# Scores of both units of a tile at once in four row tiles, and the subtraction directly behind the maximum

## The chip, the core and the metric

The kernel runs on one core of a Trainium2 chip. TensorE multiplies, VectorE, ScalarE and GpSimd work on elements, SyncE (SP) issues DMAs. Each engine works through its own list of instructions in order and waits on semaphores. The metric is the device time of one execution in microseconds; the time before is the median of 3 runs, 1131.77 us (1130.36 to 1134.24).

## The reference

Two cross-attention layers with 16 heads of 32, over 4 x 2048 rows of 512 and a context of 4 x 77 rows. What is computed:

```
xn, fn = layernorm(x), layernorm(ctx)            # with gamma and beta
q, k, v = xn @ Wq, fn @ Wk, fn @ Wv              # 16 heads of 32
x1 = x + softmax(q @ k.T / sqrt(32)) @ v         # layer 0
Q, K, V = x1 @ W1q.T + bq, ctx @ W1k.T + bk, ctx @ W1v.T + bv
c = softmax(Q @ K.T / sqrt(32)) @ V              # layer 1
result = layernorm(c @ Wo.T + bo + x1) * g + b
```

## The kernel before

Keys and values are made first. Then the 8192 rows go through in 16 blocks of 512, each of 4 tiles of 128 rows. A tile has two units in each layer: unit u = 2 * tile + half works on 8 of the 16 heads, 8 x 77 = 616 scores a row. A round m does layer 0 of block m and layer 1 of block m - 1, 8 steps each; below (a, b) is step b of layer a. Every engine has its own `round_` with the order of its work, written by hand; the tables `plan`, `plan_16` and `plan_17` (L89 to L96) say which "items" TensorE makes in which step, one at place 0 and one at place 1. Items are turns of a tile (zT, xT, cT: four transposes on TensorE), projections of queries (qa for layer 0, qb for layer 1: 12 matmuls of 512 columns) and the output projection (wo, also 12). The items use three banks of PSUM in turn, so an item waits until the low part of the third item before it has been taken (`s_low`, L760 to L762).

A unit goes this way. TensorE makes its scores (`make_scores`, L801), VectorE finds the maximum of each head (`find_top`, L1145) and subtracts it (`subtract_top`, L1151), ScalarE takes the exponential twice, once into the high part in f16 and once in f32 (`exponent`, L947), GpSimd makes the low part (`low_part`, L601), SP turns both with DMA transposes (`turn`, L452), TensorE weighs the values (`weigh_values`, L824, 15 matmuls, called heads below), and VectorE inverts the denominators (`invert`, L1163) and scales (`norm_heads`, L1168).

In step u TensorE makes the scores of unit u + 2, the items of the step (that of place 0 in the middle of the projection, where place 1 is one; `midway`, L678 to L683 and L793), and the heads of unit u - 1. VectorE in step u finds the maximum of unit u + 1, takes the low part of the place-0 item of the step before (`take_low`, L1111), subtracts for unit u + 1, inverts for unit u - 2, takes the low part of the place-1 item, scales unit u - 2 and, in some steps, makes statistics (L1179). The scores stand in four banks of PSUM: two halves, by the unit's parity, of two banks. Those of unit n are written when the subtraction of unit n - 2 is done. The scores of 4 heads at a time are made in two row tiles of 64 rows: 2 heads each, against keys that are laid out block by block with zeros between, so that one matmul has 154 columns.

Of the kernel before, what the change touches and what calls it, by code (L numbers as in the profile page):

```python
# [13 lines left out]
P = 128  # L14
# [27 lines left out]
def build(nc, x, ctx_in, ctxT_in, wq0, wk0, wv0, gx, bx, gf, bf, w1T, bq1, bk1, bv1, woT, bo, lng, lnb, out):  # L42
# [127 lines left out]
    with ctx:  # L170
# [154 lines left out]
        def by_rows(a):  # L325

            return a.rearrange("p (r g c) -> p r g c", r=2, g=2)

        def by_heads(a):

            return a.rearrange("p (g r c) -> p r g c", r=2, g=2)
# [359 lines left out]
        def _(pe):  # L691
# [109 lines left out]
            def make_scores(layer, b, u):  # L801

                t, half = u // 2, u % 2
                n = unit(layer, b, u)
                if u < 2:
                    pe.wait_ge(s_low, MISC.done("qb" if layer else "qa", 2 * u + 1, b))
                    if u == 0:
                        pe.wait_ge(s_k[layer], (b // PER_BATCH) * (16 * GH) + 16 * GH)
                if not is_int(n, 2):
                    pe.wait_ge(s_sub, n - 2)  # L810
                elif u == 1:
                    pe.wait_ge(s_bq1, 1)
                q = qT[layer]
                for g in range(2):
                    for n, (i, j) in enumerate(((HI, HI), (HI, LO), (LO, HI))):
                        for r in range(2):
                            rows, cs = slice(r * 64, (r + 1) * 64), slice(r * 2 * C, (r + 1) * 2 * C)
                            mm = pe.matmul(scores[:, half, r, g * 2 * C:(g + 1) * 2 * C],  # L818
                                           q[i][rows, 2 * half + g, t * P:(t + 1) * P],
                                           k_now[layer][rows, j, 2 * half + g, cs], start=(n == 0), stop=(n == 2),  # L820
                                           skip_group_check=True)
                mm.then_inc(s_scores, 1)
# [19 lines left out]
            def round_(m, odd):  # L842
                for layer in range(2):
                    for u in range(UNITS):
                        last, after_next = (unit_at(m, layer, u + i) for i in (-1, 2))
                        if after_next:
                            make_scores(*after_next)
                        do_misc(m, odd, layer, u, 1, midway=lambda: do_misc(m, odd, layer, u, 0))
                        if is_int(m, -1) and (layer, u) == (1, 3):
                            second_query_bias()  # L850
                        if last:
                            weigh_values(*last)
# [149 lines left out]
        def _(dve):  # L1002
# [138 lines left out]
            def seen_scores(u):  # L1141
                return scores[:, u % 2, :, 0:GK].rearrange("p g (h c) -> p g h c", c=C), \
# [139 lines left out]
```

## Time and profile before

| | |
|---|---|
| median of 3 runs | 1131.77 us (1130.36 to 1134.24) |
| profiled execution | 1124.84 us, span 1123.1 us |
| mean granted clock of TensorE | 0.974 |
| busy share of the span | TensorE 90%, VectorE 80%, GpSimd 64%, ScalarE 56% |
| matmuls | 10256, of them 3072 for scores |

The span reaches from the first to the last instruction. The granted clock is the share of 2.4 GHz that TensorE was given; it has two levels, 1.0 and 0.5. Matmuls overlap, so a matmul's duration is longer than what it adds; the distance of two starts tells more.

### The profile page before, as it was taken

The numbers are of one execution on the slowest core, as the hardware profiler recorded it, in microseconds if no ns is written. First come the engines' busy times: TensorE is split into PE (matmuls) and PEld (weight loads), VectorE is DVE, ScalarE is ACT, GpSimd is POOL, SyncE is SP. The second block draws the span as 40 slices with busy tenths as digits, with TensorE's granted clock in tenths as the row PEclk, the third lists the DMA queues.
The fourth block names the chain that finished last, engine by engine and source line by source line (L and its number), as shares of the span: only waits on it lengthen the run. The fifth ranks groups of instructions, "written<-read, shape, count | busy, mean of one in ns | idle before, by whom it ended". The sixth has DMA issues, their size and how long they took to land.

```text
span 1123.1 us, 27304 instructions
## 1 busy us (share of the span) xinstructions
PE 1014.7 (90%) x10256; PEld 803.9 (72%) x10256; DVE 893.8 (80%) x1860; ACT 632.3 (56%) x991; POOL 721.9 (64%) x977
## 2 busy tenths in 40 slices
PE   5985989999899999999899999999999999998875
PEld 4764767777677777777677777777777777776763
DVE  5856688888888888888788888888888888888675
ACT  3535556566565656566566656566565566564441
POOL 4206354776767685876757686776768686857664
PEclk9978999999999999999899999999999999999997
DMA  7646476675758687775847586685947587665532
GB/s 268 211 124 145 98 153 125 126 161 109 176 106 168 106 175 129 135 153 112 172 94 169 109 170 134 130 158 110 175 106 164 110 179 128 126 122 107 106 79 81
DMA packets 394403, 154.75 MB, mean 138 GB/s; under 512 B 362733, under 2 KB 363245, under 8 KB 394273
## 3 DMA queue, kind: packets, MB, share of 16 engines
q1 hardware_dynamic: 394273, 153.02, 65.1%
q8 instruction: 82, 1.34, 0.5%
q14 instruction: 48, 0.39, 0.1%
HBM read 29.69 MB, written 21.32 MB: 45 GB/s over the span
## 4 chain that ended last, share of the span: by engine, by line
PE 70%; DVE 10%; DMA 6%; ACT 5%; issue 4%; POOL 3%; SPq 1%; POOLq 0%; DVEq 0%; ACTq 0%
PE misc L685 34%; PE misc L796 15%; PE heads_out L836 8%; PE scores L818 7%; DMA probT<-part 6%; PE misc L782 4%; DVE prob L1157 2%; ACT part L954 1%; DVE xT L1129 1%; ACT prob L955 1%; DVE top L1149 1%; ACT xT L937 1%; DVE zc L1119 1%; DVE stat L1134 1%; DVE cT L1129 1%
## 5 line engine op out<-in xcount | busy, mean ns | idle before, releaser
L608 POOL TENSOR_TENSOR part<-prob,part 128x616 f16<-128x616 f32 x256 | 337.4, 1318 | 295.2 <-ACT prob L955 284.7
L685 PE MATMUL misc<-xT,w_q 128*128 128x512 f32 x1536 | 399.0, 406 | 4.9 <-DVE xT L1129 4.9
L685 PEld LDWEIGHTS misc<-xT,w_q 128*128 128x128 f32 x1536 | 278.5, 189 | 74.3 <-DVE xT L1129 5.7
L954 ACT ACTIVATE part<-prob 128x616 f16<-128x616 f32 x256 | 182.7, 714 | 192.8 <-DVE prob L1157 139.9
L836 PEld LDWEIGHTS heads_out<-v_now,probT 128*128 128x128 f16 x3840 | 159.5, 99 | 113.5 <-issue 62.1
L836 PE MATMUL heads_out<-v_now,probT 128*128 128x66 f16 (+1 forms) x3840 | 188.4, 202 | 52.5 <-DVE zc L1175 22.3
L796 PE MATMUL misc<-w_o,cT 128*128 128x512 f32 x768 | 210.8, 415 | 18.5 <-DVE cT L1129 9.2
L1157 DVE TENSOR_TENSOR prob<-scores,top 128x616 f32<-128x616 f32 x256 | 203.4, 795 | 8.1 <-POOL part L608 3.5
L935 ACT ACTIVATE q_all<-misc,cols 128x512 f16<-128x512 f32 x128 | 88.1, 688 | 204.3 <-PE misc L685 204.2
L1149 DVE TENSOR_REDUCE top<-scores 128x8 f32<-128x616 f32 x256 | 199.3, 779 | 0.7 <-PE scores L818 0.6
L955 ACT ACTIVATE prob<-prob 128x616 f32<-128x616 f32 x256 | 180.1, 703 | 0.0
L796 PEld LDWEIGHTS misc<-w_o,cT 128*128 128x128 f32 x768 | 140.3, 194 | 53.7 <-DVE cT L1129 12.5
L818 PE MATMUL scores<-k_now,q_all 64*128 64x154 f16 x3072 | 149.8, 231 | 4.3 <-DVE prob L1157 4.3
L1166 DVE RECIPROCAL rden<-heads_out 128x8 f32<-128x8 f32 x256 | 52.0, 203 | 103.2 <-PE heads_out L836 103.1
L818 PEld LDWEIGHTS scores<-k_now,q_all 64*128 64x128 f16 x3072 | 100.0, 95 | 20.4 <-DVE prob L1157 5.4
L1129 DVE TENSOR_TENSOR xT<-misc,xT 128x512 fp32r<-128x512 f32 x128 | 85.7, 671 | 30.7 <-ACT xT L937 28.9
L1126 DVE SCALAR_TENSOR_TENSOR q_all<-misc,cols,q_all 128x512 f16<-128x512 f32 x128 | 95.6, 747 | 17.0 <-ACT q_all L935 17.0
L586 POOL TENSOR_TENSOR x<-x,xin 128x512 f32<-128x512 f32 x64 | 82.1, 1283 | 7.9 <-DVE x L1175 7.9
L599 POOL TENSOR_TENSOR zc<-zc,rows_bc 128x512 f32<-128x512 f32 x61 | 78.3, 1284 | 4.8
L597 POOL TENSOR_TENSOR zc<-zc,rows_bc 128x512 f32<-128x512 f32 x61 | 78.4, 1285 | 4.4 <-ACT zc L944 4.4
L937 ACT ACTIVATE xT<-misc 128x512 fp32r<-128x512 f32 x128 | 74.5, 584 | 8.2 <-PE misc L782 8.2
L544 POOL TENSOR_TENSOR rstd<-rstd,minus_half 128x1 f32<-128x1 f32 (+1 forms) x129 | 72.4, 561 | 10.1
(89 smaller groups left out, 911.5 us busy)
## 6 DMA issues: line engine op xcount, KB each, us to landing
xnew<-x SPq DMA_DIRECT2D x64, 256.0 KB, 3.1
xin<-xnew SPq DMA_DIRECT2D x64, 256.0 KB, 2.6
result<-zc SPq DMA_DIRECT2D x64, 256.0 KB, 3.3
probT<-part SPq DMA_TRANSPOSE x512, 2.7
value_images<-v_now SPq DMA_DIRECT2D x2, 1584.0 KB, 7.8
v_now<-value_images SPq DMA_DIRECT2D x8, 396.0 KB, 3.7
x<-w_turned SPq DMA_DIRECT2D x3, 1024.0 KB, 7.9
k_now<-k_all SPq DMA_DIRECT2D x32, 38.5 KB, 2.2
```

The lines of the kernel that those rows point to most:

```text
L608: pool.tensor_tensor(by_heads(parts[LO][u % 2][:, 0:UK]), by_rows(prob[u % 2]), by_heads(parts[HI][u % 2][:, 0:UK]), ALU.subtract).then_in ...
L685: mm = pe.matmul(dst, w[a][:, k, g * P:(g + 1) * P], act[b][:, k, :], start=(n == 0), stop=(n == 3 * KC - 1))
L796: mm = pe.matmul(bank, cT[i][:, k, t * P:(t + 1) * P], w_o[j][:, k, :], start=(n == 0), stop=(n == 3 * KC - 1))
L818: mm = pe.matmul(scores[:, half, r, g * 2 * C:(g + 1) * 2 * C], q[i][rows, 2 * half + g, t * P:(t + 1) * P], k_now[layer][rows, j, 2 * hal ...
L836: mm = pe.matmul(y[:, h0 * VW:h1 * VW], probT[i][u % TURNS][:, c, :], vnow(layer, j, half, s, h1 - h0), start=(c == 0 and i == HI and j == ...
L935: act.activation(dst, src, ACT.Identity, bias=cols[:, bias_col[kind], t:t + 1]).then_inc(s_high, 1)
L954: act.activation(by_heads(parts[HI][u % 2][:, 0:UK]), by_rows(p), ACT.Exp).then_inc(s_phigh, 1)
L955: act.activation(p, p, ACT.Exp).then_inc(s_exp, 1)
L1126: dve.scalar_tensor_tensor(dst, src, cols[:, bias_col[kind], t:t + 1], high, ALU.add, ALU.subtract).then_inc(s_low, 1)
L1129: dve.tensor_tensor(dst, src, high.bitcast(F32), ALU.subtract).then_inc(s_low, 1)
L1149: dve.tensor_reduce(mx, s, AX.X, ALU.max).then_inc(s_top, 1)
L1157: dve.tensor_tensor(prob[u % 2].rearrange("p (g h c) -> p g h c", g=2, c=C), s, mx.unsqueeze(3).to_broadcast([P, 2, GH, C]), ALU.subtract) ...
```

## The change

`make_scores` is called in every second step, for both units of a tile. It makes 4 heads at a time in four row tiles of 32 rows, one head each, with 77 columns: 48 matmuls for a tile in place of 24 of 154 columns. Row tile r writes bank r. It waits until both units of the tile before have been subtracted, and reports both of its units at its end. It is called in the middle of the step's projection, behind the place-0 item; where the place-1 item is a turn or there is none, behind the items. In the steps between, heads are followed directly by the items. VectorE subtracts directly behind the maximum, and takes the low part of the place-0 item after that. The views of scores, maxima and probabilities change from two pieces to four, with runs of 77 where the heads are put in order.

```diff
-            return a.rearrange("p (r g c) -> p r g c", r=2, g=2)
+            return a.rearrange("p (r g c) -> p r g c", r=GH, g=2)
...
-            return a.rearrange("p (g r c) -> p r g c", r=2, g=2)
+            return a.rearrange("p (g r c) -> p r g c", r=GH, g=2)
...
-                t, half = u // 2, u % 2
+                t = u // 2
                 n = unit(layer, b, u)
-                if u < 2:
-                    pe.wait_ge(s_low, MISC.done("qb" if layer else "qa", 2 * u + 1, b))
-                    if u == 0:
-                        pe.wait_ge(s_k[layer], (b // PER_BATCH) * (16 * GH) + 16 * GH)
-                if not is_int(n, 2):
-                    pe.wait_ge(s_sub, n - 2)
-                elif u == 1:
+                if u == 0:
+                    pe.wait_ge(s_low, MISC.done("qb" if layer else "qa", 3, b))
+                    pe.wait_ge(s_k[layer], (b // PER_BATCH) * (16 * GH) + 16 * GH)
+                if is_int(n, 1):
                     pe.wait_ge(s_bq1, 1)
+                else:
+                    pe.wait_ge(s_sub, n - 1)
                 q = qT[layer]
-                for g in range(2):
-                    for n, (i, j) in enumerate(((HI, HI), (HI, LO), (LO, HI))):
-                        for r in range(2):
-                            rows, cs = slice(r * 64, (r + 1) * 64), slice(r * 2 * C, (r + 1) * 2 * C)
-                            mm = pe.matmul(scores[:, half, r, g * 2 * C:(g + 1) * 2 * C],
-                                           q[i][rows, 2 * half + g, t * P:(t + 1) * P],
-                                           k_now[layer][rows, j, 2 * half + g, cs], start=(n == 0), stop=(n == 2),
-                                           skip_group_check=True)
-                mm.then_inc(s_scores, 1)
+                for half in range(2):
+                    for g in range(2):
+                        f = 2 * half + g
+                        for n, (i, j) in enumerate(((HI, HI), (HI, LO), (LO, HI))):
+                            for r in range(GH):
+                                rows = slice(r * HD, (r + 1) * HD)
+                                mm = pe.matmul(key_bank(r)[:, f * C:(f + 1) * C], q[i][rows, f, t * P:(t + 1) * P],
+                                               k_now[layer][rows, j, f, r * C:(r + 1) * C], start=(n == 0),
+                                               stop=(n == 2), skip_group_check=True)
+                mm.then_inc(s_scores, 2)
...
-                        if after_next:
-                            make_scores(*after_next)
-                        do_misc(m, odd, layer, u, 1, midway=lambda: do_misc(m, odd, layer, u, 0))
+                        pair = after_next if u % 2 == 0 else None
+                        main = item_at(m, layer, u, 1)
+                        inside = main is not None and main[0] not in targets
+
+                        def between():
+                            do_misc(m, odd, layer, u, 0)
+                            if pair and inside:
+                                make_scores(*pair)
+
+                        do_misc(m, odd, layer, u, 1, midway=between)
                         if is_int(m, -1) and (layer, u) == (1, 3):
                             second_query_bias()
+                        if pair and not inside:
+                            make_scores(*pair)
...
-                return scores[:, u % 2, :, 0:GK].rearrange("p g (h c) -> p g h c", c=C), \
-                    top[:, u % 2, :].rearrange("p (g h) -> p g h", g=2)
+                half = u % 2
+                banks = scores[:].rearrange("p a b c -> p (a b) c")[:, :, half * 2 * C:(half + 1) * 2 * C]
+                return banks.rearrange("p r (g c) -> p r g c", c=C), \
+                    top[:, half, :].rearrange("p (r g) -> p r g", g=2)
...
-                        take_low(item_at(*step_before(m, layer, u), 0), odd)
                         if ahead:
                             subtract_top(*ahead)
+                        take_low(item_at(*step_before(m, layer, u), 0), odd)
```

## Rows read from the trace of the kernel before

**Rows 1.** The page: busy us (share) xinstructions; shares of the chain.

```profile
PE 1014.7 (90%) x10256; PEld 803.9 (72%) x10256; DVE 893.8 (80%) x1860; ACT 632.3 (56%) x991; POOL 721.9 (64%) x977
...
PE 70%; DVE 10%; DMA 6%; ACT 5%; issue 4%; POOL 3%; SPq 1%; POOLq 0%; DVEq 0%; ACTq 0%
```

**Rows 2.** Groups of instructions: busy us, mean ns | idle before, releaser.

```profile
L1157 DVE TENSOR_TENSOR prob<-scores,top 128x616 f32<-128x616 f32 x256 | 203.4, 795 | 8.1 <-POOL part L608 3.5
...
L954 ACT ACTIVATE part<-prob 128x616 f16<-128x616 f32 x256 | 182.7, 714 | 192.8 <-DVE prob L1157 139.9 <-DMA probT<-part 50.9
...
L818 PE MATMUL scores<-k_now,q_all 64*128 64x154 f16 x3072 | 149.8, 231 | 4.3 <-DVE prob L1157 4.3
```

**Rows 3.** Timeline of PE, steps (0,1) to (0,4): start, us, what.

```profile
507.51 3.06 PE L685 MATMUL misc<-xT,w_q 128*128 128x512 f32 x12
510.41 0.73 PE L836 MATMUL heads_out<-v_now,probT 128*128 128x66 f16 x15
511.07 0.57 PE L818 MATMUL scores<-k_now,q_all 64*128 64x154 f16 x12
511.57 1.65 PE L796 MATMUL misc<-w_o,cT 128*128 128x512 f32 x6
513.06 0.60 PE L782 MATMUL misc<-ident,zn 128*128 128x128 f32 x4
...
514.90 0.73 PE L836 MATMUL heads_out<-v_now,probT 128*128 128x66 f16 x15
...
517.00 0.71 PE L836 MATMUL heads_out<-v_now,probT 128*128 128x66 f16 x15
...
518.92 0.96 PE L796 MATMUL misc<-w_o,cT 128*128 128x512 f32 x3 [0.71 <-DVE xT L1129]
```

**Rows 4.** Timeline from 506.99 to 507.01: a block's first pair.

```profile
507.00 0.24 PE L818 MATMUL scores<-k_now,q_all 64*128 64x154 f16 x2
```

**Rows 5.** Timeline of PE at the end: heads directly before a projection.

```profile
1106.75 0.73 PE L836 MATMUL heads_out<-v_now,probT 128*128 128x66 f16 x15
1107.32 1.63 PE L796 MATMUL misc<-w_o,cT 128*128 128x512 f32 x6
```

**Rows 6.** Timeline of DVE, steps (0,2) to (0,4).

```profile
511.17 0.21 DVE L1166 RECIPROCAL rden<-heads_out 128x8 f32<-128x8 f32 x1 [1.30 <-PE heads_out L836]
...
513.15 0.77 DVE L1149 TENSOR_REDUCE top<-scores 128x8 f32<-128x616 f32 x1
514.33 0.69 DVE L1129 TENSOR_TENSOR xT<-misc,xT 128x512 fp32r<-128x512 f32 x1 [0.42 <-ACT xT L937]
...
518.19 0.68 DVE L1129 TENSOR_TENSOR xT<-misc,xT 128x512 fp32r<-128x512 f32 x1
```

**Rows 7.** Windows: length, busy us (x) by engine, PEclk, DMA share, GB/s.

```profile
554.25:618.99 64.74, 61.71 (x624) 48.68 (x625) 52.55 (x113) 37.72 (x60) 44.73 (x62) 0.96 0.65 138
618.99:680.98 61.99, 59.26 (x624) 46.98 (x625) 52.54 (x113) 37.72 (x60) 44.72 (x62) 1.00 0.73 145
...
546.00:552.80 6.80, 3.75 (x64) 2.97 (x58) 5.20 (x11) 3.78 (x8) 2.86 (x6) 1.00 0.97 191
552.80:559.60 6.80, 6.34 (x30) 4.54 (x27) 3.90 (x7) 3.17 (x7) 5.62 (x8) 0.50 0.91 209
```

**Rows 8.** Timeline of PE where the clock fell.

```profile
552.18 0.71 PE L836 MATMUL heads_out<-v_now,probT 128*128 128x66 f16 x15 [1.88 <-DMA probT<-part]
```

**Rows 9.** Timeline of PE, steps (1,1) to (1,3), a round earlier.

```profile
480.43 0.73 PE L836 MATMUL heads_out<-v_now,probT 128*128 128x66 f16 x15
...
485.50 0.72 PE L836 MATMUL heads_out<-v_now,probT 128*128 128x66 f16 x15 [1.17 <-DVE zc L1175]
```

**Rows 10.** Timeline of DVE, steps (1,3) and (1,5) of that round.

```profile
482.35 0.79 DVE L1149 TENSOR_REDUCE top<-scores 128x8 f32<-128x616 f32 x1
...
489.54 0.69 DVE L1129 TENSOR_TENSOR cT<-misc,cT 128x512 fp32r<-128x512 f32 x1 [0.85 <-ACT cT L937]
```

**Rows 11.** The chain of waits over that stretch.

```profile
482.30 5.38 DMA probT<-part
```

More of the change, by code:

```diff
@@ L1156, in subtract_top @@
                     dve.wait_ge(s_plow, n - 2)
-                dve.tensor_tensor(prob[u % 2].rearrange("p (g h c) -> p g h c", g=2, c=C), s,
-                                  mx.unsqueeze(3).to_broadcast([P, 2, GH, C]),
+                dve.tensor_tensor(prob[u % 2].rearrange("p (r g c) -> p r g c", g=2, c=C), s,
+                                  mx.unsqueeze(3).to_broadcast([P, GH, 2, C]),
                                   ALU.subtract).then_inc(s_sub, 1)
```

## The prediction

> **What bounds the kernel now.** I read the page first: TensorE is busy 90% of the span, and the chain of waits runs over TensorE for 70%, over VectorE for 10% and over DMA for 6% [rows 1]. So TensorE's work is the first limit, but a third of the chain is something else, and the question is where. For that I went through one steady round (16 steps, layer by layer, four tiles of two units each) in the timelines of TensorE and VectorE. (a, b) below is step b of the loop for layer a.
>
> The reader is to see three kinds of stretch. From the projection of step (1,5) to that of (0,2), and again over (0,6) to (1,1), TensorE runs without a gap and VectorE waits for it, as the 1.30 us before the reciprocal show [rows 6]. From (0,2) to (0,5) VectorE is the busy one: TensorE stood still before the projection of (0,4) until the low part of zT1 was made (its heads began at 517.00, the projection at 518.92) [rows 3, 6]. And over (1,2) to (1,4), where there are only turns, a chain of DMA transposes sets the time: one of 5.38 us, then ScalarE, then the low part of cT0, which ends at 490.23; the projection of (1,5) needs it and follows 0.15 later, some 9.95 us after the heads at 480.43 [rows 9 to 11]. An undisturbed round lasts 61.99 us [rows 7].
>
> **What leaves TensorE.** A block of scores is now 12 matmuls once a step: heads start at 510.41, scores at 511.07, projection at 511.57; heads followed directly by a projection take 0.57 [rows 3, 5]. So the block takes 0.66 + 0.50 - 0.57 = 0.59 us, rounded 0.6 for a first interval in the projection that may be a little longer behind it. The two matmuls of a pair start together: both lie within 0.24 us though one takes 0.23 [rows 2, 4]; six pairs stretch over 0.57 - 0.23 = 0.34 us from first to last start [rows 3], 0.068 a pair, which is 154 columns at 2.4 GHz (0.064) and a little. The rest of 0.59, about 0.19, is the change of row tiling in and out.
>
> **What comes.** 48 matmuls of 77 columns once in two steps, in 12 groups of four. Not shown in the trace, so bounded: if four start together as two do, a group takes 77 columns, 0.035 us, and the block 12 x 0.035 = 0.42 plus 0.19 for the change = 0.61. If every matmul costs what one costs now in the mean (0.34 / 11 = 0.031 us), it is 48 x 0.031 = 1.49 plus 0.19 = 1.68. I take the low end, since the pair's two starts are not 0.031 apart; both stay for the range. In the middle of a projection the block opens the projection's pipeline a second time: heads to projection loses no more than the one 128-column load, and the second half has to load again, which I put at 0.11 (a plain projection is 2.90 for 12 matmuls, its half with entry 1.49 [rows 3], so 2 x 1.49 - 2.90 = 0.08, rounded up). The block inside costs 0.72. Per tile: 2 x 0.6 out, 0.72 in, -0.48 us of TensorE; over 128 tiles -61 us if all of it were on the path.
>
> **Where it lies on the path**, by round:
> (1,5) to (0,2), TensorE-bound: five blocks out (3.0), two in (1.44): -1.6 us. VectorE keeps up: its 1.30 us of idling take the later start of every second maximum.
> (0,2) to (0,4): this is the step on which the forecast rests. The maximum for unit (0,4) now waits for a block in the middle of the projection of (0,2). From the heads' start at 510.41 that is 0.57 to the projection, 1.49 to the turns inside (511.57 to 513.06), 0.43 for them (3.33 with, 2.90 without), 0.10 + 0.39 to the block's last matmul, 0.25 until it is seen: 3.23. VectorE would be free for it at 513.15, 2.74 after those heads [rows 3, 6]. So 0.5 later. Then the swap: the low part of zT1 comes behind the subtraction instead of ahead of it, 0.71 (0.80 less the overlap). What the swap gives back here is the 0.42 that VectorE now waits for the high part of zT0. From the reciprocal at 511.17 to the end of that low part (518.19 + 0.68) it takes 7.70 now [rows 6]; after, 7.70 - 0.42 + 0.71 + 0.50 = 8.5. The projection of (0,4) needs this low part for its bank, so it begins 9.3 after the heads of step (0,1), where it is 8.5 now (510.41 to 518.92). TensorE would be ready at 7.0: 0.57 to the projection, 3.33 + 0.72 for it, 0.57 for heads, 0.9 for eight turns, 0.3 for the scaling that the next heads wait for, 0.57 for them. So it idles 2.3 us in one piece, where the gap now is 1.0. From projection (0,2) to projection (0,4) it is 7.35 now and 9.3 - 0.57 = 8.75 after: +1.4. Nearly all that the first stretch won is gone. Queued behind the waiting projection are the score block of the tile after next and the heads of (0,3), so VectorE idles in turn (1.7 us) until the block is there.
> (0,4) to the heads of (1,0): five blocks out, three in, -0.84; the projection of (0,5) waits 0.3 for the low part of zT2 which the same swap has delayed: -0.5.
> (1,2) to (1,4): four blocks leave a chain that they are not on. The maximum for (1,4) began 1.92 after the heads at 480.43 [rows 9, 10]; now the block stands behind eight turns and is seen at 2.25: +0.33. VectorE has no idle time before the low part of cT0 but 0.85 us directly ahead of it [rows 10], and the subtraction moved ahead fills just that. So the +0.33 arrives at the projection of (1,5). +0.35.
> Sum: -1.6 + 1.4 - 0.5 + 0.35 = -0.35 us a round, for 14 rounds' worth -5 us. Filling and emptying of the pipeline have few projections and wait for DMA transposes; nothing there.
>
> The other edits: the maximum and subtraction read the same 616 elements in four pieces instead of two, and the high part is written in runs of 77 instead of 154. The subtraction takes 795 ns in the mean, the exponential with its permuted write 714 [rows 2]. I take no change; the far end, 5% on each, would be 0.04 us a unit on VectorE, 5 us in all where it is bound. No DMA is added or moved; the transposes on SP come when the exponentials do.
>
> **The clock.** The granted clock is the second term. Between 546.00 and 552.80 TensorE was busy 3.75 of 6.80 us, with 1.88 us of waiting for a transpose just ahead of the heads at 552.18; from 552.80 it ran at 0.50, that is 1.2 GHz, for 6.80 us [rows 7, 8]. The round that follows took 64.74 us against 61.99 [rows 7]. After the change two places in each round look like that one or worse: 2.3 us idle behind turns and one set of heads before (0,4), and over 2 us between turns and heads in (1,3), where the gap is 1.17 now [rows 9] and grows by the 0.35 and by the score block that leaves. A fall costs half of the time it lasts if it lies on projections, 1.7 to 3.4 us, and little among the turns. I take 1.6 us as the mean and 12 rounds in which one such fall is met: +19 us.
>
> Profiled time 1124.84 (span 1123.1 and 1.7 around it); the median of the runs is 1131.77, 6.9 above. 1131.8 - 5 + 19 = 1146 us.
>
> **Rivals.**
> B, the walk holds but the clock stays: 1131.8 - 5 = 1127. For it: a gap of this kind is needed to make the clock fall, and the undisturbed rounds with 1.0 us gaps kept 1.00. Against: the gaps more than double. Chance 0.20, 1119 to 1135.
> C, faster by much: VectorE's order isn't the limit that I make it, and the saving arrives in the two long TensorE-bound stretches and in half of the third: 12 of 16 steps, 12 x 0.24 = 2.9 us a round, 40 us, less up to 15 if (0,4) still waits: 1090 to 1117, say 1100. For it: the chain is 70% TensorE. Against: the low part of zT1 stands where the sum above has it. Chance 0.22.
> D, the four row tiles don't run together: each matmul costs its own 0.031. The block then costs 1.68 + 0.11 against 1.2 for the two that go: +0.6 us a tile where TensorE is bound, and every maximum behind a block is later by 1.1 more: +60 to +90, 1190 to 1220; with groups as slow as pairs are (0.068), +0.4 a tile on TensorE against C's saving, about 1165. From 0.08 us a group on nothing is saved. Against: the common start of a pair. Chance 0.11. The Trainium skill (TensorE: Matmul & The Clock Gate, "Wait — 56ns, not 53.3ns?") says that matmuls never start less than about 25 ns apart, however few columns they have. An estimate by that page would be 48 x 25 ns = 1.2 us for the columns, near the dear end. The pair that starts within 0.01 us [rows 4] speaks against applying it across row tiles.
> A, my forecast: 0.42, own range 1136 to 1162. The remaining 0.05 is the finer pieces making VectorE or GpSimd slower, 1135 to 1150.
>
> A difference of 0.3% (3.4 us) is about what a measurement of this kernel can tell from none. Faster than that: C and half of B, 0.32. Within, the other half of B and some of A's low side: 0.13. Slower: A, D and the rest, 0.55. Range for 8 in 10: 1098 to 1172.
>
> **What would show it.** The score block as x48 with last start 0.4 us after the first (D: over 0.7). Blocks gone between heads and projection in odd steps. TensorE's idle time before the projection of (0,4) above 2 us, released by VectorE's low part; a maximum of every second unit released by the score block. Granted clock below 0.974 with more stretches at 0.50, each behind such a gap. If the idle time before (0,4) is under 1 us, the walk is wrong and C holds; if it is there and the clock stays near 0.97, B.

## The result and the profile after

The changed kernel takes 1177.84 us in the median of 4 runs (1175.82 to 1179.30), the kernel before beside it 1131.07: a ratio of 1.0434, interval 1.0404 to 1.0464. It is slower by 47 us. The forecast was 1146 with a range up to 1172: the right side, and 32 us too little. The profiled executions took 1175.82 and 1124.84 us and so lie 51 us apart; what is read from traces below adds up to that. Of the runs below, one kernel (e5u_start_unswap) was profiled in an execution of a slower kind, 1160.32 us beside three of 1140 to 1150, so its median is taken from those three and its values from the trace stand in brackets.

The page of the profile after: busy time by engine, the granted clock in 40 slices of the span (tenths), the shares of the chain of waits, and two groups (busy us, mean ns | idle before, releaser).

```profile
span 1174.1 us, 33416 instructions
PE 1009.6 (86%) x13328; PEld 796.1 (68%) x13328; DVE 906.2 (77%) x1860; ACT 634.0 (54%) x991; POOL 721.6 (61%) x977
PEclk9975989989899999989899999989899999999888
...
PE 64%; DVE 19%; POOL 5%; DMA 4%; issue 4%; ACT 2%; SPq 2%; POOLq 0%; DVEq 0%; ACTq 0%
...
L1160 DVE TENSOR_REDUCE top<-scores 128x8 f32<-128x616 f32 x256 | 201.9, 789 | 106.5 <-PE scores L819 106.4
...
L819 PE MATMUL scores<-k_now,q_all 32*128 32x77 f16 x6144 | 87.7, 209 | 8.3 <-DVE prob L1168 7.7
```

Against [rows 1] VectorE has gone from 10% of the chain to 19%, and TensorE's busy share has fallen though the span grew. The maximum, which hardly waited for scores before, now waits 106 us. The clock row dips again and again to 8 in the middle, where that of before has a single 8 among its 9s. The mean granted clock is 0.914 against 0.974.

TensorE's timeline of the changed kernel over steps (0,1) to (0,7) (start, us, what; in brackets the idle time before and what ended it), the part that answers to [rows 3]:

```profile
665.11 3.05 PE L685 MATMUL misc<-xT,w_q 128*128 128x512 f32 x12
668.00 0.73 PE L836 MATMUL heads_out<-v_now,probT 128*128 128x66 f16 x15
668.56 1.63 PE L796 MATMUL misc<-w_o,cT 128*128 128x512 f32 x6
670.03 0.60 PE L782 MATMUL misc<-ident,zn 128*128 128x128 f32 x4
670.56 0.60 PE L819 MATMUL scores<-k_now,q_all 32*128 32x77 f16 x48
671.09 1.67 PE L796 MATMUL misc<-w_o,cT 128*128 128x512 f32 x6
672.61 0.73 PE L836 MATMUL heads_out<-v_now,probT 128*128 128x66 f16 x15
...
674.61 0.72 PE L836 MATMUL heads_out<-v_now,probT 128*128 128x66 f16 x15 [0.35 <-DVE x L1186]
677.55 2.66 PE L796 MATMUL misc<-w_o,cT 128*128 128x512 f32 x6 [2.21 <-DVE xT L1138]
...
684.06 1.67 PE L796 MATMUL misc<-w_o,cT 128*128 128x512 f32 x6 [0.20 <-DVE xT L1138]
...
688.09 1.62 PE L685 MATMUL misc<-xT,w_q 128*128 128x512 f32 x6
689.64 0.60 PE L819 MATMUL scores<-k_now,q_all 32*128 32x77 f16 x48
690.17 1.66 PE L685 MATMUL misc<-xT,w_q 128*128 128x512 f32 x6
691.68 0.73 PE L836 MATMUL heads_out<-v_now,probT 128*128 128x66 f16 x15
692.24 3.05 PE L685 MATMUL misc<-xT,w_q 128*128 128x512 f32 x12
695.13 0.73 PE L836 MATMUL heads_out<-v_now,probT 128*128 128x66 f16 x15
695.69 1.65 PE L685 MATMUL misc<-xT,w_q 128*128 128x512 f32 x6
```

The 48 matmuls of a block have their first and last start 0.41 us apart (they stretch over 0.60, and the last of them takes 0.19). Two projections with all that stands between them, 688.09 to 695.69, take 7.60 us, where they took 8.1. From the projection of (0,2) to that of (0,4) it is 677.55 - 668.56 = 8.99 us, 7.35 before. And the six matmuls at 677.55 stretch over 2.66 us, where the same six took 1.65.

VectorE's timeline around that gap, against [rows 6]:

```profile
675.29 0.77 DVE L1160 TENSOR_REDUCE top<-scores 128x8 f32<-128x616 f32 x1
676.09 0.80 DVE L1168 TENSOR_TENSOR prob<-scores,top 128x616 f32<-128x616 f32 x1
676.81 0.68 DVE L1138 TENSOR_TENSOR xT<-misc,xT 128x512 fp32r<-128x512 f32 x1
...
681.77 0.80 DVE L1160 TENSOR_REDUCE top<-scores 128x8 f32<-128x616 f32 x1 [3.28 <-PE scores L819]
```

The low part of zT1 comes behind the subtraction and ends at 677.49; 0.06 later the projection begins. Then VectorE waits 3.28 us for a block that stands in the middle of this very projection.

Windows of the changed kernel (length, busy us by engine in the order PE, PEld, DVE, ACT, POOL, granted clock, DMA), against [rows 7]:

```profile
674.40:677.80 3.40, 0.98 (x16) 0.86 (x17) 3.32 (x9) 1.77 (x4) 3.11 (x6) 1.00 0.46 86
677.80:681.20 3.40, 3.40 (x26) 2.44 (x29) 0.69 (x2) 1.32 (x3) 2.91 (x6) 0.51 0.84 212
705.10:708.50 3.40, 1.19 (x24) 0.95 (x21) 3.37 (x7) 3.40 (x6) 2.02 (x3) 1.00 1.39 193
708.50:711.90 3.40, 3.40 (x72) 2.95 (x69) 2.22 (x6) 1.33 (x3) 1.98 (x5) 0.52 0.76 187
649.01:714.26 65.25, 58.62 (x817) 46.11 (x817) 53.34 (x113) 37.87 (x62) 44.37 (x59) 0.95 0.78 141
```

Behind each of the two gaps of this round the clock fell to 1.2 GHz. In the gap before (0,4) TensorE had been busy 0.98 us of 3.40, in that of (1,3) 1.19 us. Over the 13 steady rounds 12 of the 30 falls lie behind the first of these gaps and 12 behind the second. The other 6 lie behind a third, of 1.4 to 1.9 us, between the heads of (1,4) and the projection of (1,5), which waits there for VectorE's low part of cT0.

For all comparisons below a round is cut at five places of TensorE's timeline: (a) projection (1,5) to projection (0,2), (b) to projection (0,4), (c) to projection (0,5), (d) to the heads in (1,1), (e) to the next projection (1,5). A clean round is one in which the clock never fell, the shortest of its kind, and its values stand in columns (a) to (e); the mean is over the 13 steady rounds. The last two columns add up the stretches at half clock that begin between 150 and 1050 us of the profiled execution.

| kernel, us | (a) | (b) | (c) | (d) | (e) | clean round | mean round | half clock | stretches |
|---|---|---|---|---|---|---|---|---|---|
| before | 21.2 | 7.35 | 4.51 | 19.54 | 9.32 | 61.93 | 62.78 | 17 | 3 |
| after | 19.6 | 8.97 | 4.97 | 18.69 | 10.27 | (62.5) | 66.31 | 116 | 30 |

The changed kernel has no clean round. The values of its row are the least of each stretch over its rounds; they add up to 62.5. The first filling experiment below, with the same order of work, has a clean round, and it takes 62.48. Stretch (e) differs from round to round even where the clock never fell, since it waits for DMA transposes: in the kernel before from 9.32 to 10.97 us, 10.01 in the mean of all rounds. The other four stretches hardly vary without a fall.

### The profile page after: what moved, and what is told of

The parts are those of the page before. It is cut to its first block, busy times and chain, and to the rows that moved or that the text cites. A ratio compares the mean times of both kernels' runs of the same rounds, so it can differ in the third digit from the quotient of the medians.

```text
span 1174.1 us, 33416 instructions
## 1 busy us (share of the span) xinstructions
PE 1009.6 (86%) x13328; PEld 796.1 (68%) x13328; DVE 906.2 (77%) x1860; ACT 634.0 (54%) x991; POOL 721.6 (61%) x977
## 4 chain that ended last, share of the span: by engine, by line
PE 64%; DVE 19%; POOL 5%; DMA 4%; issue 4%; ACT 2%; SPq 2%; POOLq 0%; DVEq 0%; ACTq 0%
PE misc L685 30%; PE misc L796 14%; PE heads_out L836 8%; PE scores L819 6%; PE misc L782 6%; DVE top L1160 5%; DVE prob L1168 4%; DMA probT<-part 3%; DVE xT L1138 3%; POOL part L608 2%; DVE stat L1143 1%; DVE zc L1128 1%; POOL rstd L544 1%; DVE cT L1138 1%; POOL x L586 1%
## 5 line engine op out<-in xcount | busy, mean ns | idle before, releaser
L685 PE MATMUL misc<-xT,w_q 128*128 128x512 f32 x1536 | 408.4, 409 | 5.7 <-DVE xT L1138 5.4
L963 ACT ACTIVATE part<-prob 128x616 f16<-128x616 f32 x256 | 185.5, 725 | 207.7 <-DVE prob L1168 132.1
L1160 DVE TENSOR_REDUCE top<-scores 128x8 f32<-128x616 f32 x256 | 201.9, 789 | 106.5 <-PE scores L819 106.4
L796 PE MATMUL misc<-w_o,cT 128*128 128x512 f32 x768 | 232.4, 448 | 52.2 <-DVE xT L1138 30.0
L836 PE MATMUL heads_out<-v_now,probT 128*128 128x66 f16 (+1 forms) x3840 | 196.9, 206 | 71.3 <-DVE zc L1186 33.2
L836 PEld LDWEIGHTS heads_out<-v_now,probT 128*128 128x128 f16 x3840 | 165.5, 101 | 134.0 <-issue 70.7
L796 PEld LDWEIGHTS misc<-w_o,cT 128*128 128x128 f32 x768 | 153.8, 212 | 89.0 <-DVE xT L1138 32.8
L819 PEld LDWEIGHTS scores<-k_now,q_all 32*128 32x128 f16 x6144 | 70.0, 102 | 41.0 <-issue 31.2
L819 PE MATMUL scores<-k_now,q_all 32*128 32x77 f16 x6144 | 87.7, 209 | 8.3 <-DVE prob L1168 7.7
```

The costliest lines, as they stand in the source:

```text
L685: mm = pe.matmul(dst, w[a][:, k, g * P:(g + 1) * P], act[b][:, k, :], start=(n == 0), stop=(n == 3 * KC - 1))
L796: mm = pe.matmul(bank, cT[i][:, k, t * P:(t + 1) * P], w_o[j][:, k, :], start=(n == 0), stop=(n == 3 * KC - 1))
L819: mm = pe.matmul(key_bank(r)[:, f * C:(f + 1) * C], q[i][rows, f, t * P:(t + 1) * P], k_now[layer][rows, j, f, r * C:(r + 1) * C], start=( ...
L836: mm = pe.matmul(y[:, h0 * VW:h1 * VW], probT[i][u % TURNS][:, c, :], vnow(layer, j, half, s, h1 - h0), start=(c == 0 and i == HI and j == ...
L963: act.activation(by_heads(parts[HI][u % 2][:, 0:UK]), by_rows(p), ACT.Exp).then_inc(s_phigh, 1)
L1160: dve.tensor_reduce(mx, s, AX.X, ALU.max).then_inc(s_top, 1)
```

## The experiments

Theory K: most of the loss is the clock, which falls behind the two long gaps that the new order opens. Rival W: the order itself, late scores and late low parts, costs the time, and the falls lie where TensorE waits anyway. The kernels ran in four groups, each beside the kernel before: e1, e2, e5 and e6 (its median there 1127.73), e3, e4, e5u and e7 (1129.34), e8, e9 and e10 (1127.21), e11 (1128.17). The times of two groups are compared to 2 or 3 us at best; the ratios are the safer measure. The mean rounds and the clock are from each kernel's profile; (b) is the value of most rounds with full clock.

| kernel | median us | ratio (interval) | mean round | (b) | half clock, stretches |
|---|---|---|---|---|---|
| after | 1177.84 | 1.0434 (1.0404 to 1.0464) | 66.31 | 8.97 | 116, 30 |
| e1_fill04 | 1156.51 | 1.0240 (1.0192 to 1.0288) | 64.89 | 8.96 | 68, 15 |
| e6_fill_both | 1147.82 | 1.0168 (1.0133 to 1.0204) | 64.08 | 8.97 | 37, 8 |
| e2_unswap | 1129.17 | 0.9998 (0.9981 to 1.0015) | 62.49 | 8.07 | 78, 17 |
| e3_swap_alone | 1138.75 | 1.0094 (1.0063 to 1.0125) | 64.01 | 8.18 | 10, 3 |
| e5_start | 1133.98 | 1.0045 (1.0015 to 1.0075) | 63.35 | 8.20 | 106, 25 |
| e5u_start_unswap | 1144.16 | 1.0145 (1.0091 to 1.0198) | (64.48) | (8.60) | (116, 21) |
| e4_rows_each_step | 1179.95 | 1.0448 (1.0400 to 1.0496) | 66.13 | 8.39 | 92, 21 |
| e7_start_fill | 1118.84 | 0.9922 (0.9898 to 0.9947) | 62.05 | 8.20 | 37, 7 |
| e9_before_fill | 1127.23 | 0.9999 (0.9980 to 1.0018) | 63.00 | 7.60 | 17, 3 |
| e10_unswap_fill | 1119.25 | 0.9931 (0.9903 to 0.9959) | 61.77 | 8.07 | 24, 5 |
| e8_start_fill_ct0 | 1111.39 | 0.9859 (0.9826 to 0.9893) | 61.42 | 8.20 | 27, 5 |
| e11_three_fills | 1113.16 | 0.9857 (0.9817 to 0.9897) | 61.44 | 8.20 | 20, 4 |

**e1_fill04: the first gap filled.**

```diff
+            def fill(n, kind, t, b):
+                earlier = MISC.done(kind, t, b) - BANKS
+                pe.wait_ge(s_low, earlier)
+                for _ in range(n):
+                    pe.matmul(bank_of(kind, t, b)[:, 0:256], w_q0[HI][:, 0, 0:P], w_q0[HI][:, 0, 0:256],
+                              start=True, stop=True, skip_group_check=True)
...
                         if last:
                             weigh_values(*last)
+                        if 1 <= m < BLOCKS - 1 and (layer, u) == (0, 3):
+                            fill(14, *item_at(m, 0, 4, 0))
```

> The changed kernel with 14 more matmuls of 256 columns (their result is written to a PSUM bank that is free there and never read) between the heads of step (0,3) and the projection of (0,4), in rounds 1 to 14, where TensorE stands still for 2.40 us in every round. They take some 1.7 us, so they fit in the gap. Theory K (most of the loss is the clock, which falls behind each of the two long gaps of a round): the half-clock stretch behind this gap disappears in 14 rounds, each gives back half of 3.4 us, 1.7; time 1178 - 24 = 1154, mean clock 0.914 to 0.94. Rival W (the loss is the order itself: late scores, late low parts; the falls lie where TensorE waits anyway): the clock stays higher or not, the time moves by under 5 us.

Measured: 1156.51, 21 us less than the changed kernel. TensorE's timeline of this kernel at the same place:

```profile
471.16 0.73 PE L836 MATMUL heads_out<-v_now,probT 128*128 128x66 f16 x15 [0.34 <-DVE x L1195]
471.72 1.91 PE L846 MATMUL misc<-w_q 128*128 128x256 f32 x14
474.09 1.65 PE L796 MATMUL misc<-w_o,cT 128*128 128x512 f32 x6 [0.46 <-DVE xT L1147]
```

From these heads to the projection it is 2.93 us, in the changed kernel 677.55 - 674.61 = 2.94: the wait is the same, and (b) is the same to 0.01. But the six matmuls take 1.65 and not 2.66, and (c) is 4.97 in all rounds, where its mean was 6.25. So work that nobody reads, put into a wait, gave back 1.4 us a round, nearly all of it in (c). The stretches at half clock are half as many. K's number was 24 us, W's under 5.

**e6_fill_both: the second gap too**, 8 matmuls ahead of the heads in (1,3).

```diff
+                        if 1 <= m < BLOCKS - 1 and (layer, u) == (1, 3):
+                            fill(8, *item_at(m, 1, 4, 0))
                         if last:
                             weigh_values(*last)
```

> As e1_fill04, and 8 such matmuls more in step (1,3), between the turn of xT2 and the heads, behind the low part of xT0 that frees their bank: the second gap, 2.48 us a round. K: both falls of a round go, 1178 - 28 x 1.7 = 1130, mean clock about 0.97; if the clock falls at the second gap all the same (the 8 can only begin about 1.2 us into it), the time is that of e1_fill04. W: within 5 us of 1178.

Measured: 1147.82, another 9 us, clock 0.953. In direction K; but 18 us short of its 1130. Its mean round is still 1.30 us longer than that of before, 17 us over 13 rounds. 0.54 of this is order: its clean rounds take 62.47 us, those of before 61.93. The rest lies in rounds with a fall or a late transpose. Of the 8 stretches left, 5 begin 0.6 to 0.9 us after the start of the projection (1,5), behind the third gap (1.3 to 1.5 us), which neither filling touches; 2 more lie behind waits for DMA transposes and one ahead of the 13 rounds. So filling two gaps gives back 30 of the 47 us.

**e9_before_fill: the control**, both fillings (8 and 8) in the kernel before.

> The kernel before with 8 unread matmuls of 256 columns in each of the same two gaps (1.0 us before the projection of (0,4), 1.5 us in (1,3), behind the low part of xT0). The control for the fillings: its clock fell in only 3 places of the steady rounds (17 us at half speed), so there is at most 0.5 x 17 = 8 us to give back, and the filling of the first gap (8 x 0.13 = 1.07 us) just about fills 1.0 us. K: within 5 us of before. If the fillings bring 10 us or more here, what they bring to the changed kernels says nothing on the change's falls.

Measured: 1127.23 against 1127.21. Filling brings nothing in sum. The first filling is 0.25 too long here ((b) 7.60 for 7.35), because TensorE's idle time there is 0.71 us [rows 3] and not the 1.0 that was expected. That costs some 3 us over 13 rounds, so a gain of as much would not be seen; but there are as many stretches at half clock as before, 3. So the 21 and 30 us above came from undoing what the change had caused.

**e2_unswap: VectorE's old order in the changed kernel.**

```diff
+                        take_low(item_at(*step_before(m, layer, u), 0), odd)
                         if ahead:
                             subtract_top(*ahead)
-                        take_low(item_at(*step_before(m, layer, u), 0), odd)
```

> The changed kernel with VectorE's old order: low part of the place-0 item first, then the subtraction. The gap before the projection of (0,4) gets shorter by one subtraction, 0.71 us, to about 1.7 us. K: the order gives 0.7 x 14 = 10 us, and behind the shorter gap the clock falls in half of the rounds at most, 12 us more: 1156. W: the order alone, 10 us: 1168. If the swap was worth something elsewhere (the exponential starts 0.6 earlier), the time stays at 1178 or rises.

Measured: 1129.17, 49 us less than the changed kernel and level with the kernel before. Both theories were far too careful: 22 and 10 us. TensorE's timeline at the two gaps of this kernel:

```profile
460.67 0.73 PE L836 MATMUL heads_out<-v_now,probT 128*128 128x66 f16 x15 [0.29 <-DVE x L1186]
462.77 1.66 PE L796 MATMUL misc<-w_o,cT 128*128 128x512 f32 x6 [1.37 <-DVE xT L1138]
...
491.33 0.72 PE L836 MATMUL heads_out<-v_now,probT 128*128 128x66 f16 x15 [2.08 <-DVE zc L1186]
```

The gap before (0,4) is 1.37 where it was 2.21, and behind it the clock holds (six matmuls in 1.66). So (b) loses 8.97 - 8.07 = 0.90 us, and (c), no longer at half clock, goes from 6.25 to 4.64 in the mean: 2.5 us a round from one shortened gap, 33 of the 49 us. The rest is 0.57 us a round in (e), 0.45 in (a) and 0.28 in (d). Behind the gap of (1,3), still 2.08, it falls as before, in 12 of 13 rounds. In stretch (e) the swap had a price that neither theory had listed. In the changed kernel the block in (1,4) comes so late that the maximum waits for it, and the low part of cT0 stands behind maximum and subtraction. VectorE and ScalarE of the changed kernel there:

```profile
711.88 0.80 DVE L1160 TENSOR_REDUCE top<-scores 128x8 f32<-128x616 f32 x1 [1.14 <-PE scores L819]
712.71 0.80 DVE L1168 TENSOR_TENSOR prob<-scores,top 128x616 f32<-128x616 f32 x1
713.43 0.68 DVE L1138 TENSOR_TENSOR cT<-misc,cT 128x512 fp32r<-128x512 f32 x1
```

```profile
711.81 0.58 ACT L946 ACTIVATE cT<-misc 128x512 fp32r<-128x512 f32 x1
```

ScalarE's part ends at 712.39, before the maximum does (712.68); VectorE's begins behind the subtraction, at 713.43, and the projection (1,5) follows at 714.26. With the low part first it could have begun 0.7 us earlier. At full clock (e) takes 9.64 us at the least in e10_unswap_fill (old order) and 10.28 in e6_fill_both.

**e3_swap_alone: the swap in the kernel before.** The same diff as above with the signs turned.

> The kernel before with the swap alone: subtraction directly behind the maximum, low part of the place-0 item after it; scores as before, one unit a step in two row tiles. Theory S (the swap costs by its place in front of low parts for which TensorE waits, whatever the scores do): the projection of (0,4) comes 0.7 - 0.4 = 0.3 us later a round and waits 1.6 instead of 1.0, the low part of cT0 about as before since its ScalarE part is what is late there; +0.3 to +0.5 us a round, 1132 to 1136, with few more falls of the clock. Rival J (the swap is dear only together with the late score block, which makes the maximum late so that the subtraction lands in front of the awaited low part without slack): within 3 us of before.

Measured: 1138.75, +9.4 us, clock 0.974 as before. This is the price of the swap as order alone, without the clock: (b) 8.18 for 7.35 and (e) 0.6 more in clean rounds. The two add up to more than 9.4 us over 13 rounds; the mean round grew by 1.23 us, 16 us, and the two profiled executions differ by 13.4, the rest being what the rounds outside and the spread of the runs take. Theory S, then, at about three times its price a round; J, for which the swap is dear only with late scores, falls. Stretch (b) got 0.83 longer, not the 0.3 expected. VectorE's timeline shows why the 0.42 us of waiting in [rows 6] did not come back:

```profile
520.14 0.68 DVE L1129 TENSOR_TENSOR xT<-misc,xT 128x512 fp32r<-128x512 f32 x1
521.15 0.21 DVE L1166 RECIPROCAL rden<-heads_out 128x8 f32<-128x8 f32 x1 [0.33 <-PE heads_out L836]
```

With the wait ahead of the low part gone, the reciprocal behind it comes sooner and waits for the heads instead. A wait moved, it did not go.

**e5_start: the block at the start of every second step.**

```diff
+                        if pair:
+                            make_scores(*pair)
 
                         def between():
                             do_misc(m, odd, layer, u, 0)
-                            if pair and inside:
-                                make_scores(*pair)
...
-                        if pair and not inside:
-                            make_scores(*pair)
```

> The changed kernel with the score block of a tile at the start of every second step, ahead of the items, not in the middle of the projection. The maximum for unit (0,6) no longer waits for the projection of (0,4): VectorE's 3.28 us of waiting for the scores there go. K and W agree that the order gets better, by about 1.5 us a round (21 us) and by 0.1 a tile for the projection that isn't cut (8 us where TensorE is bound). K: the two gaps, 1.8 and 2.5 us, stay and with them most falls: 1150. W: the loss is mostly the late scores, so the time comes to 1125 or less.

Measured: 1133.98, 44 us less than the changed kernel, although the clock hardly rose (0.919, 105 us at half). TensorE and VectorE of this kernel before (0,4):

```profile
652.94 0.73 PE L836 MATMUL heads_out<-v_now,probT 128*128 128x66 f16 x15 [0.29 <-DVE x L1183]
655.28 0.83 PE L819 MATMUL scores<-k_now,q_all 32*128 32x77 f16 x48 [1.61 <-DVE prob L1165]
656.04 2.93 PE L796 MATMUL misc<-w_o,cT 128*128 128x512 f32 x6
```

```profile
655.14 0.68 DVE L1135 TENSOR_TENSOR xT<-misc,xT 128x512 fp32r<-128x512 f32 x1
...
656.40 0.42 DVE L1183 TENSOR_TENSOR x<-heads_out,rden 128x256 f32<-128x256 f32 x1
656.74 0.79 DVE L1157 TENSOR_REDUCE top<-scores 128x8 f32<-128x616 f32 x1
```

The wait of the projection is now used for the block, so the maximum has its scores at once (no 3.28), the low part of zT1 runs beside the block, and (c) in full-clock rounds is 3.89 for 4.97. The clock falls all the same. This was closer to W (1125) than to K (1150), but it does not mean that the falls are free here. The least values of the five stretches add up to 60.8 us, 1.1 less than before and 1.7 less than in the changed kernel: that is the better order, 22 us of the 44 over 13 rounds. The mean round lies 2.6 us above this sum; in the changed kernel it lies 3.9 above its own, and in the kernel before 0.9. So the disturbed rounds, most of them disturbed by falls, still take 1.7 us a round more than before, and that hides what the order has won.

**e5u_start_unswap: that, with the old order.**

> e5_start (block of a tile at the start of every second step) with VectorE's old order as well. In e2_unswap the old order gave 0.9 us before (0,4) and 0.7 before (1,5). Here the block waits for the subtraction of unit (0,5), which the old order puts behind the low part of zT1, so the projection of (0,4) follows both by the block's 0.5: no gain there or 0.5 lost, 0.7 won before (1,5). Theory S + K: 1134 - 5 = 1129, clock as in e5_start (0.92) or higher. If the swap is bad wherever it stands: 1134 - 30 = 1104.

Measured: 1144.16, 10 us more than e5_start (ratio 1.0145 against 1.0045). Here the swap is right: the block waits for the subtraction, so the subtraction should come first ((b) 8.60 without the swap, 8.20 with it). Only (e) is better without (9.57 against 9.96 at the least). The expected 1129 had up to 0.5 us lost before (0,4) against 0.7 won before (1,5); at the least, 0.4 is lost in (b), 0.3 in (d), and 0.4 won in (e). The swap is neither good nor bad as such; it depends on which of its two products TensorE waits for first.

**e4_rows_each_step: four row tiles, but one unit a step at its start**, old order.

```diff
-                if not is_int(n, 2):
-                    pe.wait_ge(s_sub, n - 2)
-                elif u == 1:
+                if is_int(n, 1):
                     pe.wait_ge(s_bq1, 1)
+                else:
+                    pe.wait_ge(s_sub, n - 1)
...
+                    f = 2 * half + g
                     for n, (i, j) in enumerate(((HI, HI), (HI, LO), (LO, HI))):
-                        for r in range(2):
...
+                        for r in range(GH):
+                            rows = slice(r * HD, (r + 1) * HD)
```

> The kernel before with four row tiles of 32 rows, but one unit a step at the step's start: 24 matmuls of 77 columns in 6 groups (6 x 0.038 + 0.19 = 0.42 us) in place of 0.60, and, since each unit now lies in all four banks, a wait for the subtraction of the unit just ahead (one unit later than before). VectorE's old order. If the wait is free (the subtraction ends 0.4 us ahead of the block in the rows of before), TensorE saves 0.2 a step where it is bound, 12 x 14 x 0.2 = 33 us, less what more falls of the clock take (the work in the turn steps gets less): 1100 to 1120. If the later wait binds instead (steps with statistics, where the subtraction comes up to 0.8 later), TensorE stands at each such block and the time comes to 1130 or more.

Measured: 1179.95, as slow as the changed kernel; the expectation's second branch, 1130 or more, held. The waits of this kernel (who waited for whom: us in total, times, longest):

```profile
PEld scores L819 <- DVE prob L1159: 112.3, 108, 2.2
PE scores L819 <- DVE prob L1159: 110.1, 129, 3.0
```

The wait for the last unit's subtraction stops TensorE 129 times; in the kernel before it was 4.3 us in all [rows 2]. Four row tiles of one unit write all four banks, so TensorE has to wait until the unit ahead has been read out of them: that is what the pairs of the change are for. The block itself got as short as reckoned (group of 24: first to last start 0.2).

**e7_start_fill: e5_start with both gaps filled** (8 and 8).

> e5_start with 8 unread matmuls of 256 columns ahead of the block of (0,4) and 8 in (1,3) behind the low part of xT0. K: the falls at the gaps go (25 in the steady rounds of e5_start, about two a round), each gives back some 1.5 us: 1134 - 30 = 1104, clock 0.96. If in e5_start the falls lie where TensorE waits anyway (its time came down by 44 us with hardly fewer falls, which speaks for it): 1130.

Measured: 1118.84, 15 us less than e5_start (30 and 4 were expected) and faster than the kernel before, 0.9922. So the falls of e5_start did cost, about 0.8 us for each of the 18 that went.

**e10_unswap_fill: e2_unswap with both gaps filled** (9 and 12).

> The changed kernel with VectorE's old order (e2_unswap, 1129, 78 us at half speed in 17 stretches of the steady rounds) and 9 and 12 unread matmuls in the two gaps. With the order and the clock both put right, the row tiles and the rarer blocks show what they are worth: K: 17 falls go, 17 x 1.3 = 22 us: 1107, rounds of about 60.7 us (before: 61.9). If the gain of e2_unswap over the changed kernel was mostly its higher clock, nothing new comes here and it is 1125.

Measured: 1119.25, 10 us less than e2_unswap; 12 stretches at half clock fewer. So the falls left in e2_unswap did cost, about 0.8 us each, less than the 1.3 expected. They lay nearly all in (e), whose mean went down by 0.4 us only.

**e8_start_fill_ct0: e7 with the old order in the one step (1,5).**

```diff
+                        awaited = (layer, u) == (1, 5)
+                        if awaited:
+                            take_low(item_at(*step_before(m, layer, u), 0), odd)
                         if ahead:
                             subtract_top(*ahead)
-                        take_low(item_at(*step_before(m, layer, u), 0), odd)
+                        if not awaited:
+                            take_low(item_at(*step_before(m, layer, u), 0), odd)
```

> e7_start_fill (block at the step's start, swap, both fillings; 1119) with the old order in one step of the round only, (1,5), where the projection waits for the low part of cT0 and the subtraction stood ahead of it. S: 0.4 us a round, the difference of e5_start and e5u_start_unswap in this stretch (7.56 and 7.17 in the rounds with full clock): 1119 - 6 = 1113. Else 1119.

Measured: 1111.39, ratio 0.9859 (0.9826 to 0.9893): with the next one the fastest kernel here, 1.4% ahead of the kernel before. (e) takes 9.45 at the least for 9.96 in e7_start_fill, so 7 us as expected. Clean rounds take 60.3 us for 61.9.

**e11_three_fills: a third filling**, 7 matmuls between the heads of (1,4) and the projection (1,5).

> e8_start_fill_ct0 (1111, 5 stretches at half clock left in the steady rounds, 27 us) with 7 more unread matmuls in the third gap of a round, between the heads of step (1,4) and the projection of (1,5), some 1.2 us long, in the bank that this projection will write. K: up to 5 falls fewer, 5 x 1.3 = 6 us: 1105; if those falls come from the rounds with a late transpose, where TensorE stands 2.5 us and more at heads and not here, the time stays at 1111; 0.9 us of filling fit into the gap, so it isn't slower.

Measured: 1113.16, ratio 0.9857: nothing. The trace of e8_start_fill_ct0 shows why there was nothing to win: of its 5 stretches 3 begin after 1006 us, behind the 13 rounds, and the other 2 lie in rounds where TensorE waited 1.88 and 2.97 us for DMA transposes.

## Why the prediction was right or wrong

**The block.** Right. 0.42 us forecast for its columns, 0.41 measured, -0.48 a tile forecast where TensorE is bound, 7.60 - 8.1 = -0.5 measured. Four row tiles do start together, and rival D falls. The Trainium skill (TensorE: Matmul & The Clock Gate, "Wait — 56ns, not 53.3ns?") states a floor of about 25 ns between two starts, from which the prediction estimated 1.2 us. This trace does not agree with that across row tiles: 48 matmuls start within 0.41 us, 9 ns apart in the mean.

**The order: right in (a), lucky in (b), mis-sized in (e).** Stretch (a) -1.6, measured 19.6 - 21.2 = -1.6. From the projection (0,4) to the heads in (1,1) -0.5, measured -0.4 ((c) and (d) at full clock). Stretch (b) +1.4, measured +1.6, but this was luck: two errors cancel. The swap was put at 0.71 - 0.42 = 0.29 and measured 0.83 alone (e3_swap_alone) and 0.90 in the changed kernel (e2_unswap), because the 0.42 did not come back; the late block and the rest were put at 1.1 and measured 8.07 - 7.35 = 0.72. The idle time before the projection of (0,4), put at 1.0 before and 2.3 after, is 0.71 [rows 3] and 2.2 in the traces. In (1,3) "over 2", measured 2.2.

Stretch (e) went up by 0.95 at the least and not by 0.35. The late block's part was right: forecast +0.33, measured 9.64 - 9.32 = 0.32 (e10_unswap_fill, old order). The step that failed is "the subtraction moved ahead fills just that", the 0.85 us in which VectorE idled ahead of the low part of cT0 [rows 10]. That much idle time belongs to the round that was read, in which a transpose was late. In the shortest rounds of the kernel before it is 0.23:

```profile
992.28 0.69 DVE L1129 TENSOR_TENSOR cT<-misc,cT 128x512 fp32r<-128x512 f32 x1 [0.23 <-ACT cT L937]
```

So the subtraction fills 0.23 and delays the low part by the rest, which e3_swap_alone shows by itself: (e) 9.96 for 9.32, +0.64. That the trace's 10.27 is so near the forecast 9.95 + 0.35 is luck: the least of the changed kernel was set beside a middling value of before. Least against least the order costs +0.54 us a round and not -0.35: over 13 rounds 7 us, where the sum had -5.

**The clock: this term failed, in the number of falls.** The prediction said that two places in each round look like the one where the clock had fallen, priced a fall at 1.6 us, and then took one fall in each of 12 rounds, for which it gave no reason. The trace has 30 stretches in the 13 rounds, 2 in those rounds before (and a third behind them): the clock fell at each of the two places in 12 of 13 rounds, and 6 times at a third place, before (1,5), that the prediction did not name. The price was right where TensorE is bound: with a stretch of 3.4 us (a) takes 21.1 for 19.6, and (c) and (d) together take 25.2 for 23.7, 1.5 us each. With 28 falls at its own price the sum would have been 1131.8 - 5 + 28 x 1.6 = 1172.

Between a mean round and a clean one there are now 66.31 - 62.47 = 3.84 us, and 0.85 before: +3.0 a round, 39 us over 13, for the 19 of the sum. Of these 39, some 30 lie in (a) to (d), where nothing but falls makes a round longer. About 9 lie in (e), where late transposes lengthen rounds too, so how much of them is the clock's is not shown. Order and clock together: 7 + 39 = 46 of the 51 us between the two profiled executions; 5 lie outside the 13 rounds.

**That the two cannot simply be added** the sum did not see. The experiments give 30 us for filling the gaps and 49 for taking back the swap, both out of the same 47. A gap 0.9 us shorter took its own 0.9 and the fall behind it away. So the 39 us are what the falls cost in this order, not a property of the falls.

**The rivals.** B (the clock stays) and C (much faster) did not hold: what the prediction named as signs of A stands in the trace, the 2.2 us before (0,4), the maximum waiting for every second block, the stretches at half clock each behind a gap, though for 6 of the 30 behind one that it had not named.

**Open.** Whether the falls behind the third gap in e6_fill_both would go with a filling there was not tried: e11_three_fills filled it in a kernel that had hardly such falls left. What single falls cost ranges from 0.8 us (e2 to e10, e5 to e7) to 1.4 us (after to e1). The falls of the first kind lie mostly in (e), where the round also waits for DMA transposes, those of the second in (c); that this is the reason was not tested by itself.

## What to carry to other kernels

Shortening the busiest engine's work is worth only what the order around it lets through: before moving a producer, list which of its products that engine waits for first, and put them in that order; here this one reordering separates 1178 from 1129 us. When a change opens gaps like these in TensorE's stream, count a fall of the clock for each of them in each round (here 24 in 26), as the trace shows behind one of them, and try unread matmuls in them before judging the change. And take the value of a stretch from all rounds, least against least and mean against mean, not from the one that happens to be on the page.

## What the runs showed of the hardware

Twelve groups of four matmuls of 32 rows and 77 columns, each group in four row tiles, have 0.41 us between their first and last start, 0.41 / 11 = 0.037 us a group, a little over their columns at 2.4 GHz (0.032); the 0.068 of a pair with 154 columns was as close to its own (0.064).

Gaps of 2.21 us before (0,4) were followed by 1.2 GHz in 12 of 13 rounds, gaps of 1.37 us (e2_unswap) and 1.54 us (e3_swap_alone) at the same place by 2.4 GHz in all 13. Fourteen matmuls with no reader held it at 2.4 GHz with the same gap between useful work; in the kernel before, where the idle time is 0.71 us and the clock holds by itself, such fillings changed nothing (ratio 0.9999).

The length of a gap does not decide alone. In e5_start all nine gaps of 1.6 us before the heads of (1,3) were followed by 1.2 GHz, and in e6_fill_both 5 of 9 gaps of 1.3 to 1.5 us before (1,5) were. So what else happens around a gap plays a part; which part was not tested.
